# A graph block with convolution, messages and a GRU: GpSimd's additions held back, hT split ahead of xc, another opening, and last gates in free banks

## The edit

- GpSimd: in each step the split of c1 and the additions wait until VectorE has written k_node, and the addition of the bias to X waits until xn is written. Two c1 buffers in place of one.
- ScalarE and VectorE: hT is copied and split before xc is split; the sums join and the statistics of X take other places.
- TensorE: the transposition of y stands after 6 matmuls of the convolution; aggregation waits for each half of h0.
- Another order of the opening; messages of pair 1 move into step 2.
- The last step leaves the loop: the gates of the last pair write to banks 0, 1 and 2, with r first and the last additions in halves.

```diff
@@ sweep
-            for h in range(4 + steady, PAIRS + LAG):
+            for h in range(4 + steady, PAIRS + LAG - 1):
@@ buffers
+        ps_ghn_last, ps_r_last, ps_z_last = bank[2], bank[1], bank[0]
-        c1 = sb("c1", [P, 2, C1ROW])
+        c1 = [sb(f"c1_{q}", [P, 2, C1ROW]) for q in range(2)]
@@ gpsimd, step
                 if exists(h):
+                    pool.wait_ge(k_node_ready, 7 * (h + 1))
                     split_c1(h, q)
-                    add_pairs(h)
+                    add_pairs(h, q)
                 if exists(h + 1):
                     root_x1(h + 1)
+                    pool.wait_ge(xn1_ready, h + 2)
                 if exists(h + 2):
                     bias_x(h + 2, q)
@@ gpsimd, opening
-            root_x(0, 0)
-            pool.wait_ge(weights_in[0], 32)
-            bias_x(0, 0)
             pool.wait_ge(weights_in[3], 32)
...
+            root_x(0, 0)
+            pool.wait_ge(weights_in[0], 32)
+            bias_x(0, 0)
+            bias_x(1, 1, msg)
             root_x(1, 1)
-            pool.wait_ge(x1_ready, 1)
-            bias_x(1, 1)
             root_x1(0)
             root_x1(1)
...
+            pool.wait_ge(own_z_ready, 2)
+            root_x(2, 0)
             split_c1(0, 0)
-            add_pairs(0)
+            split_c1(1, 1)
             bias_x(2, 0)
-            root_x(2, 0)
+            add_pairs(0, 0)
+            root_x1(2)
+            root_x(3, 1)
             split_sums(0, 0)
-            split_c1(1, 1)
-            add_pairs(1)
-            root_x(3, 1)
-            root_x1(2)
             bias_x(3, 1)
+            add_pairs(1, 1)
             split_sums(1, 1)
@@ scalar, step
-                if q == 1 and exists(n):
-                    split_xc(n)
...
-                if q == 0 and exists(n):
-                    split_xc(n)
                 if exists(h + 1):
                     act.activation(hT[:, (d + 1) % 4], ps_hT, ACT.Relu).then_inc(hT_ready, 1)
+                if exists(n):
+                    split_xc(n)
@@ vector, step
                     residual0(h + 1, 1 - q, (d + 1) % 4)
-                    measure_x1(h + 1, (d + 1) % 4)
-                if q == 1 and exists(n):
-                    join(h - 1, n, 1)
+                    measure_rows(h + 1, (d + 1) % 4)
+                    combine_rows(h + 1)
                 if q == 0 and exists(n):
                     add_own_t(h)
+                if q == 1 and exists(h + 2):
+                    measure_x(h + 2, q)
                 if exists(h + 1):
                     norm_x1(h + 1, (d + 1) % 4)
+                if q == 0 and exists(h + 2):
+                    measure_x(h + 2, q)
                 if exists(h):
                     mask(h, d)
                 if exists(h + 2):
-                    measure_x(h + 2, q)
                     combine_x(h + 2)
+                if q == 1 and exists(n):
+                    join(h - 1, n, 1)
...
-                if exists(n):
-                    dve.wait_ge(xc_hi_ready, n + 1)
-                    dve.scalar_tensor_tensor(out=xc_lo[:], in0=cr, scalar=0.0, in1=xc_hi[:].bitcast(F32),
-                                             op0=ALU.max, op1=ALU.subtract).then_inc(xc_lo_ready, 1)
                 if exists(h + 1):
                     split_h(h + 1, (d + 1) % 4)
+                if exists(n):
+                    split_xc(n)
@@ tensor, step
                     message_inputs(h, d)
+                    if is_first(n):
+                        messages(1)
...
-                if exists(h - 3):
-                    if exists(h):
-                        pe.wait_ge(c1_ready, h + 1)
+                conv(0, 6)
+                if exists(h - 3) and exists(h):
+                    pe.wait_ge(c1_ready, h + 1)
                     transpose_y(h - 3)
-                conv(0, 14)
+                conv(6, 14)
@@ tensor, tail
+            def last_gates():
+                r, z, g = 0, P, 2 * P
+                q = LAST % 2
+                hp = (hT_hi[:, LAST % 4], hT_lo[:, LAST % 4])
+                cp, mp = (xc_hi[:], xc_lo[:]), (nmp_hi[q][:], nmp_lo[q][:])
+                product(ps_ghn_last, weight(WHH + g), hp, True, True).then_inc(ghn_done, 1)
+                product(ps_r_last, weight(WHH + r), hp, True, False)
+                product(ps_r_last, weight(WIH + 3 * P + r), mp, False, False)
+                product(ps_z_last, weight(WHH + z), hp, True, False)
+                product(ps_z_last, weight(WIH + 3 * P + z), mp, False, False)
+                pe.wait_ge(n_in_ready, LAST)
+                product(ps_gin, weight(WIH + 3 * P + g), mp, True, False)
+                transpose_y(LAST - 1)
+                pe.wait_ge(xc_hi_ready, PAIRS)
+                pe.wait_ge(xc_lo_ready, PAIRS)
+                product(ps_r_last, weight(WIH + r), cp, False, True).then_inc(r_done, 1)
+                product(ps_z_last, weight(WIH + z), cp, False, True).then_inc(z_done, 1)
+                product(ps_gin, weight(WIH + g), cp, False, True).then_inc(gin_done, 1)
@@ tensor, opening
+            pe.wait_ge(x1_ready, 2)
+            transpose_adj(2, 0, ps_adjT2)
             pe.wait_ge(weights_in[1], 32)
             pe.wait_ge(w1_lo_ready, 1)
-            pe.wait_ge(consts_ready, 14)
+            pe.wait_ge(consts_ready, 16)
             first_conv(0, 0)
             message_inputs(0, 0)
             transpose_h(1)
-            transpose_adj(2, 0, ps_adjT2)
             pe.wait_ge(c1_ready, 1)
             first_conv(1, 1)
             pe.wait_ge(adjT_copied, 3 * TILES)
-            own_conv(1, 0, 30)
+            own_conv(1, 0, 20)
+            aggregate(2, 2)
+            own_conv(1, 20, 40)
             pe.wait_ge(hT_ready, 2)
             transpose_k(0)
             pe.wait_ge(c1_ready, 2)
             transpose_adj(3, 1, ps_adjT3)
-            aggregate(2, 2)
-            own_conv(1, 30, 45)
+            project(2)
+            own_conv(1, 40, OWN_CONV)
             pe.wait_ge(msg_b_ready, 1)
             distances(0)
-            project(2)
-            own_conv(1, 45, OWN_CONV)
             pe.wait_ge(kern_ready, 2)
             message_inputs(1, 1)
             pe.wait_ge(adjT_copied, 4 * TILES)
             messages(0)
+            transpose_h(2)
+            pe.wait_ge(hT_lo_ready, 3)
             transpose_k(1)
             pe.wait_ge(msg_b_ready, 2)
             distances(1)
-            transpose_h(2)
-            pe.wait_ge(nmp_lo_ready, 1)
-            messages(1)
```

More of the change, by code:

```diff
@@ L283, in reload @@
                 sp.wait_ge(adjT_done, 2 * (n - 1))
-                sp.wait_ge(h0_ready, n - 1)
+                sp.wait_ge(h0_ready, 2 * (n - 1))
                 sp.wait_ge(xb_ready, n - 1)
@@ L311, in _ @@
             sweep(sp, step)
+            sp.wait_ge(out_ready, LAST)
+            sp.dma_start(y_pairs[LAST - 1], OUT[1 - LAST % 2][:]).then_inc(y_stored[1 - LAST % 2], 16)
             for b in range(2):
@@ L345, in aggregate @@
             def aggregate(n, d, out=ps_u):
-                pe.wait_ge(h0_ready, n + 1)
                 pe.wait_ge(adjT_copied, TILES * (n + 1))
                 for b in range(2):
+                    pe.wait_ge(h0_ready, 2 * n + b + 1)
                     for mt in range(NT):
@@ L569, in step @@
                     distances(h)
+                if exists(h - 3) and not exists(h):
+                    transpose_y(h - 3)
                 conv(30, 46)
@@ L607, in _ @@
             sweep(pe, step)
+            def last_gates():
[16 more added lines that the diff above has]
+                product(ps_gin, weight(WIH + g), cp, False, True).then_inc(gin_done, 1)
+            last_gates()
             for b in range(2):
@@ L618, in _ @@
         def _(act):
+            act.dma_start(cols[:], cols_in).then_inc(weights_in[3], 16)
             act.dma_start(X[0][:], x_pairs[0]).then_inc(x_loaded[0], 16)
-            act.dma_start(cols[:], cols_in).then_inc(weights_in[3], 16)
             act.dma_start(bse[:], bse_in.unsqueeze(0).broadcast_to([P, FEATS])).then_inc(weights_in[3], 16)
@@ L638, in relu_h0 @@
                                           bias=shift0[:, t:t + 1])
-                last.then_inc(h0_ready, 1)
+                    if t % NT == NT - 1:
+                        last.then_inc(h0_ready, 1)
             def copy_u(n, source=ps_u, out=uT):
@@ L666, in split_xc, with c1_parts @@
                 act.activation(xc_hi[:], cr, ACT.Relu).then_inc(xc_hi_ready, 1)
-            def first_layer_rows(n, q):
+            def c1_parts(n, q, exact):
                 act.wait_ge(c1_done, n + 1)
                 bn1 = dict(scale=bn_scale[:, 0:1], bias=bn_shift[:, 0:1])
[L673 to L676, removed]
+                if not exact:
+                    act.activation(c1_hi[:, :, 2 * q:2 * q + 2, 2:2 + QPH], ps_c1.rearrange("p (b j f) -> p f b j", b=2, f=4),
+                                   ACT.Relu, **bn1).then_inc(c1_hi_ready, 1)
+                if exact:
```

(132 more changed lines are left out.)

## The program it belongs to

```python
def block(x, adj):
    h = relu(layernorm(x))
    d = adj.sum(1) ** -0.5
    x = x + (d[:, :, None] * adj * d[:, None, :]) @ (h @ w0) + b0   # x1
    h = relu(layernorm(x))
    c = relu(bn1(conv1(h)))                       # 1 tap
    x_conv = relu(h + bn2(conv2(c)))              # 17 taps along the nodes
    s = h @ w_se.T + b_se                         # 3 features
    A = exp(-dist(s, s)) * adj
    msg = relu(h @ w_msg.T + b_msg)
    x_nmp = A @ msg
    gi = concat(x_conv, x_nmp) @ w_ih.T + b_ih
    gh = h @ w_hh.T + b_hh
    r, z = sigmoid(gi_r + gh_r), sigmoid(gi_z + gh_z)
    n = tanh(gi_n + r * gh_n)
    return x + (1 - z) * n + z * h
```

## Baseline

| what | us |
|---|---|
| time, median of 3 (range) | 454.48 (453.49 to 455.05) |
| the profiled execution, its own time | 453.31 |
| its span | 451.5 |
| busy in the span: TensorE, VectorE, ScalarE, GpSimd | 386.4, 347.7, 234.1, 165.2 |
| mean of one xn operation (48 records) | 0.692 |
| four xn operations while GpSimd is idle (at 20.94 us) | 1.11 |
| cast into k_node with no addition of GpSimd beside it (at 37.68 us) | 0.20 |
| kern times adjT in the loop (two operations) | 1.28 |
| waits of TensorE in the opening, for k_node, kR and kern | 2.61, 1.76, 4.75 |
| last product of the gates of pair 14 ends at, first r product of pair 15 starts at | 433.09, 437.64 |

### One profiled run, no edit

One profiled execution on the slowest core, in us unless ns is written; L12 is line 12 of the kernel. 1 busy time (PEld: TensorE's weight loads), 2 busy tenths in 40 slices (PEclk: granted clock), 3 DMA queues, 4 the chain that ended last, 5 costly groups with the idle time before them and its releaser, 6 DMA issues.

```text
span 451.5 us, 7082 instructions
## 1 busy us (share of the span) xinstructions
PE 386.4 (86%) x2376; PEld 340.0 (75%) x2376; DVE 347.7 (77%) x844; ACT 234.1 (52%) x513; POOL 165.2 (37%) x174
## 2 busy tenths in 40 slices
PE   6737747998899979998999979998999899987975
PEld 6536736978797968878797969787797879775953
DVE  3698396969796987979796979789796979684353
ACT  3426754575556545566556546554557554642132
POOL 3657324336243353343243533345333524140000
PEclk9986976999999999999999999999999999999888
DMA  6700202003030200303030302102030000000000
GB/s 214 246 1 1 70 0 71 3 0 94 0 96 0 72 23 1 94 1 94 1 93 0 93 0 62 31 27 66 1 94 0 25 0 25 0 25 0 25 23 23
DMA packets 26938, 19.15 MB, mean 42 GB/s; under 512 B 1440, under 2 KB 26656, under 8 KB 26784
## 3 DMA queue, kind: packets, MB, share of 16 engines
q1 hardware_dynamic: 26096, 18.55, 13.7%
q10 hardware_dynamic: 816, 0.27, 0.2%
HBM read 14.62 MB, written 4.19 MB: 42 GB/s over the span
## 4 chain that ended last, share of the span: by engine, by line
DVE 50%; PE 26%; issue 10%; ACT 8%; POOL 3%; DMA 1%; DVEq 0%; POOLq 0%; SPq 0%
DVE xn L859 6%; DVE stats L814 5%; PE psum L328 5%; PE psum L437 4%; PE psum L330 4%; PE psum L329 4%; DVE kern L1000 4%; DVE stretch_b L1015 3%; PE psum L409 3%; DVE RES L846 3%; POOL rstd L1178 3%; DVE stretch_a L1133 2%; DVE stretch_a L1137 2%; ACT stretch_a L798 2%; ACT stretch_a L657 2%
## 5 line engine op out<-in xcount | busy, mean ns | idle before, releaser
L1238 POOL TENSOR_TENSOR c_lo<-c,c_hi 128x512 fp32r<-128x512 f32 x16 | 26.1, 1631 | 77.9 <-ACT c L675 77.8
L1165 POOL TENSOR_TENSOR roots<-powers,minus_half 128x8 f32<-128x8 f32 x16 | 26.8, 1674 | 59.2 <-DVE powers L829 44.4
L1178 POOL TENSOR_TENSOR rstd<-power,minus_half 128x4 f32<-128x4 f32 x16 | 21.8, 1360 | 59.5 <-DVE power L829 59.5
L1004 DVE TENSOR_TENSOR nmp_lo<-psum,nmp_hi 128x512 fp32r<-128x512 f32 x16 | 11.1, 691 | 40.4 <-ACT nmp_hi L702 40.4
L328 PE MATMUL psum<-hT_hi,w_hi 128*128 128x512 f32 x64 | 29.4, 460 | 12.8 <-DVE hT_lo L865 12.8
L1246 POOL TENSOR_TENSOR sums_lo<-sums,sums_hi 128x650 fp32r<-128x650 f32 x16 | 24.9, 1558 | 38.2 <-ACT sums_hi L661 38.2
L637 ACT ACTIVATE h<-X,shift,scale 128x128 f32<-128x128 f32 x64 | 26.3, 483 | 22.0 <-POOL shift L1169 22.0
L685 ACT ACTIVATE kL<-psum 32x256 fp32r<-32x256 f32 x32 | 12.0, 376 | 48.7 <-PE psum L452 48.2
L472 PE MATMUL psum<-kern,msg 128*128 128x256 f32 x128 | 32.1, 396 | 4.8 <-DVE kern L1000 4.8
L859 DVE TENSOR_SCALAR xn<-RES,mean,rstd 128x128 f32<-128x128 f32 x48 | 30.3, 692 | 5.6 <-POOL rstd L1178 5.6
L351 PE MATMUL psum<-adjT,h 128*128 128x256 f32 x128 | 30.5, 381 | 3.6 <-ACT h L637 3.6
(11 more groups left out here) (150 smaller groups left out, 1130.4 us busy)
## 6 DMA issues: line engine op xcount, KB each, us to landing
ADJ<-in_adj SPq DMA_DIRECT2D x32, 256.0 KB, 3.1
X<-in_x SPq DMA_DIRECT2D x15, 256.0 KB, 3.7
out_y<-stretch_a SPq DMA_DIRECT2D x15, 256.0 KB, 2.3
stretch_a<-in_w SPq DMA_DIRECT2D x1, 1088.0 KB, 7.6
w_f<-in_wih SPq DMA_DIRECT2D x1, 384.0 KB, 4.6
X<-in_x ACTq DMA_DIRECT2D x1, 256.0 KB, 4.2
out_y<-stretch_a SPq DMA_DIRECT2D x2, 128.0 KB, 1.8
w_f<-in_whh SPq DMA_DIRECT2D x1, 192.0 KB, 3.9
```

The lines of the kernel that those rows point to most:

```text
L1165: pool.tensor_tensor(roots0[q][:], powers0[:], minus_half[:], ALU.pow).then_inc(roots0_ready, 1)
L1178: pool.tensor_tensor(rstd1[:], power1[:], minus_half[:, 0, :], ALU.pow).then_inc(rstd1_ready, 1)
```

## Timing with the edit

Change in run time: -7.8%.

The kernel after takes 418.88 us (median of 4 runs, 417.94 to 420.60) against 454.76 us (4 runs, 453.49 to 455.55) of the kernel before: ratio 0.9218, 95% interval 0.9179 to 0.9256. The profiled execution has a span of 415.8 us.

The account below looks back on a forecast made before the run. The prediction took TensorE to set the loop's pace, its waits caused by VectorE slowed by GpSimd. Savings of 15.5 (loop) + 4 (tail) + 2.5 (opening) = 22 us took 454.5 to 432.5 us, range 425 to 443.

Parts of the forecast that it names:

- TensorE sets the pace, and VectorE, slowed by GpSimd, stands behind its waits: Loop: TensorE works 45.55 us of a 49.30 us two-pair stretch; VectorE, slowed by GpSimd, is behind its main waits.
- k_node gets about 2 us a step back, xn 2.1 us in odd steps: Loop: holding GpSimd's additions gives VectorE about 2 us at k_node and 2.1 us at xn.
- Three quarters of the 20.8 us that TensorE waits for hT_lo and xn come back, 15.5 us: Loop: of TensorE's waits, 11.3 us for hT_lo and 9.5 us for xn, 15.5 us is saved.
- The wait for hT_lo goes: Loop: taking hT_lo ahead of the xc split should end TensorE's 12 waits for it, 11.3 us in all.
- The additions meet mask and statistics, and part of the gain returns: Loop: GpSimd's held additions meet VectorE work with some 2 us to spare, so only three quarters of 20.8 us is counted.
- Tail, 4 us: End of the kernel: last gates start near 433.1 us in free banks, not waiting until 437.64; 4 us saved.
- Opening, 2.5 us: Start of the kernel, where TensorE waited 2.6, 1.8 and 4.8 us: an estimated 2.5 us saved.
- The way to slower, rstd pushed back behind the held additions: Loop: stretched GpSimd work delays rstd 2 us, TensorE waits 2 us more in 13 steps: 474 us; slower given 0.04.

## Review

### Why the prediction was wrong in size

The main cause of the 35.9 us is that VectorE and GpSimd no longer collide where TensorE's next input is made, above all at k_node. Two waits of GpSimd (for k_node and for xn) added to the kernel before took it from 455.49 to 432.58 us, 22.9 us faster, with nothing else changed. With the wait for k_node taken out, the kernel after took 438.10 us against 418.88, some 16 us more by the ratios to the kernel before, each on its own chip; part of that is clock that longer stops cost.

The forecast went wrong in the size of two terms: the stops of TensorE in the loop, put at 15.5 us, gave 24.0 us with step 15, and the tail, put at 4 us, gave 8.5 us.

- **TensorE sets the pace, and VectorE, slowed by GpSimd, stands behind its waits.** Right. In twelve steps of the loop TensorE's idle time fell from 21.9 to 6.4 us while VectorE's busy time fell from 247.2 to 220.7 us.
- **k_node gets about 2 us a step back, xn 2.1 us in odd steps.** Right: k_node went from 3.25 to 0.98 us (its cast from 1.44 to 0.19), the four xn operations from 3.24 to 1.11 us. But their rank was not seen. The hold at k_node alone gave 12.2 us in the twelve steps; the hold at xn gave 7.9 us on top in the old order, and in the new order nothing: without it the kernel took 418.26 us. There it only moves the collision: 2.1 us at xn without the hold, 2.3 us at two tiny operations of the statistics with it.
- **Three quarters of the 20.8 us that TensorE waits for hT_lo and xn come back, 15.5 us.** This is the first term that was mis-sized. In twelve steps of the loop (pairs 2 to 14) the idle time did fall by 15.5 us, but the steps became 21.6 us shorter, and step 15 another 2.4 us. The sum had taken TensorE's wait rows for the whole of its stops. The rows of its weight loads show 42 stops of 33.3 us before and 6 of 8.8 us after: each stop begins under a matmul counted as busy, and twenty-four of 0.3 us or less (for c and for k_node) hardly showed in the list of TensorE's own waits. The 6.1 us of "busy" time that vanished for the same 1739 matmuls is this hidden part, 0.17 us for each of the 36 stops that went. The 2.4 us of step 15 are two stops that the sum had left out, 1.6 us for yT and 1.5 us for k_node, with one of 0.7 us for c in their place. The Trainium skill, "Perfetto Trace Analysis", section "Identifying the Most-Contended Engine", warns that matmul busy share is not a good measure of how close a kernel is to roofline, because matmuls are pipelined, and points to the busy share of the weight loads; the trace agrees that matmul busy time misleads, since it changed by 6.1 us with no change of work.
- **The wait for hT_lo goes.** Half right: 6 of 12 waits remain, 1.05 us each, in odd steps, where the two additions to own (2.19 us) and the slowed statistics still stand ahead of the split. And the six that went did not need the new order: with the two holds alone, hT_lo still behind the xc split, they were gone as well.
- **The additions meet mask and statistics, and part of the gain returns.** Right, and the size was about right: the kern products went from 0.68 to 0.79 us in the mean, and in an odd step two tiny operations of the statistics took 1.27 and 1.34 us instead of 0.17 each. They are ahead of hT_lo in VectorE's order, and 6.4 us of waits for hT_lo remain of the 20.8 us that were named, a little under a third where a quarter had been charged.
- **Tail, 4 us.** The second term mis-sized: 8.5 us. The last gates in free banks gave what was counted, 4.2 us (the tail was 34.34 us with them, and 38.52 us with the old last step put back). The account had put the late start on the bank alone; before, 3.11 us of it was TensorE waiting for yT, the output of pair 14 that it transposes, and half the clock behind that. The other 4.4 us had no term: missed was the line that moves the transposition of y behind 30 matmuls of the convolution in step 16. Before, TensorE waited 3.12 us there for yT, and the granted clock over the next 3.3 us was 0.55, which is 3.12 + 1.5 = 4.6 us by estimate; both are gone. No run takes this line out alone.
- **Opening, 2.5 us.** Not contradicted, and not priced either: 3.2 us between the two traces, 2.2 us between the means of four kernels with each opening; the four with the new one differ by 3.2 us among themselves.
- **The way to slower, rstd pushed back behind the held additions.** It did not occur: with k_node short, the split begins some 1.2 us later against the cast, not 3.4, the additions end before power is ready, and rstd itself became faster, from 1.67 us (beside VectorE's join) to 1.02 us.

Summed: 21.6 + 2.4 + 8.5 + 3.2 = 35.7 us of span, where 15.5 + 4 + 2.5 = 22 us had been forecast. Direction and mechanism held; the loop was under-counted by 8.5 us with step 15 (6.1 hidden under matmuls, 2.4 in step 15), the tail by 4.5 us. The hold at xn, half of the mechanism as told, earned nothing in the kernel as it stands.

### What to carry to other kernels

Where VectorE and GpSimd share a step, list VectorE operations whose time in the loop is several times their time alone, and make GpSimd wait until those that a later stop of TensorE depends on are done; look for them early in the order, since a delay there is handed on to later stops. Then look where the held work lands: here one hold only moved the collision to another operation ahead of the same stop, and changed nothing. Before pricing TensorE's stops, count them in the waits of its weight loads, not of its matmuls: here they showed 42 stops of 33 us where the matmuls showed 21 us. Idle time plus the hidden part of each stop (0.17 us here) fitted the measured gain best. In a drain, an engine that has independent work should do it ahead of a transposition that waits, as a long stop can also cost clock afterwards.

### What the runs showed of the hardware

- GpSimd pays too: the bias addition took 2.29 us where a kern product of VectorE had begun before it, against 1.28 us where it began before xn, and rstd 1.67 us beside the join against 1.02 us beside statistics.
- The length of a VectorE operation does not set its loss. A cast of 48 elements per partition took 1.44 instead of 0.19 us and an addition of 8 elements 1.27 instead of 0.17 us, about the rest of the GpSimd instruction beside them.
- After 3.12 us without a matmul in the drain, the granted clock over the next 3.3 us was 0.55 (a mix of its two levels, 1.2 and 2.4 GHz). Stops of up to 1.6 us in the loop of before left it at 1.00. With the k_node hold taken out of the kernel after there were six stops of 1.77 to 1.86 us in the loop: behind two of them, of 1.77 and 1.86 us, it was 0.50 for 3.3 us, behind the other four it stayed at 1.00.
